# Cross-attention and a top-2 expert layer on one core: experts in groups of two or three tiles, up weights as the stationary operand

## The chip, the cores and the metric

One core of a Trainium2 chip runs the whole program. The metric is the device time of one execution in microseconds, the median of several runs. The profile comes from one execution, whose own time is given beside its span.

## The reference, cut to what matters

Four batches of 512 tokens of width 256, so 2048 tokens. An attention block with a context of 64 rows comes first; its input and the expert layer's are layer-normalised. Then each token goes to 2 of 8 experts:

```python
logits = x_flat @ router_w + router_b
top_w, top_idx = jax.lax.top_k(softmax(logits), 2)
comb = sum(top_w[..., None] * one_hot(top_idx, 8), axis=1)
for e in range(8):
    h = gelu(x_flat @ expert_up[e].T)        # 256 -> 1024
    out_e = h @ expert_down[e].T             # 1024 -> 256
    output = output + comb[:, e:e + 1] * out_e
```

The kernel computes an expert's products only for the tokens that chose it.

## The kernel before

**Precision.** Every operand of a large product is held as a high part (type fp32r) and a low part (value minus high part), and a product is three matmuls: high x high, high x low, low x high (`three`, lines 1218 to 1222). ScalarE makes high parts by an activation, VectorE low parts by a subtraction.

**Stages.** From 0 to about 150 us the attention runs over four batches, with the router of each batch behind it. Experts 0 and 1 get their weights during that time, and their first two tiles of 128 tokens, found in the first three batches, are computed as a pair with code of their own between 150 and 189 us: `up_early` (line 1481, up weights stationary, 256 tokens moving), gelu twice from PSUM (`gelu_early`, 636: into the high part and into a plain buffer), `h_low_early` (1038), `down_early` (1494). Then comes the expert loop.

**The expert loop.** The remaining (token, expert) pairs are sorted into tiles of 128 rows, each of one expert, at least two tiles an expert, in the order of the experts; their number `nt` is known at run time alone. VectorE computes a table (lines 1083 to 1136) with a column per tile: weight buffer, column of row indices, the expert whose weights are to be split during this tile. TensorE turns it (1583), VectorE copies it as integers to `tab` (1140), and every engine reads its registers from there. Per tile:

- GpSimd gathers 128 rows by an indirect DMA into `xr` (`gather`, 438 to 451; the issue is L450) and later accumulates the tile's result into the output by another (`add`, 453 to 461; L460). Each accumulation waits for the one before. A tiny operation (`settle`, L407) stands before each issue.
- TensorE turns the rows (`x_turn_f`, L1547, two transposes of 128 x 128), ScalarE makes the high part (L668), VectorE the low one (L1149).
- Up product (`up_product`, 1558): the rows are the stationary operand, the weights move, 512 columns at a time, 12 matmuls (L1220 to L1222). Its result has tokens on partitions.
- ScalarE applies gelu (L677). TensorE turns the result (`h_turn`, L1555, eight transposes), ScalarE makes its high part (L673), VectorE its low part (L1155).
- Down product (`down_product`, 1570): eight times a matmul over 512 columns (high and low weights side by side, L1577) and one over 256 (L1578). ScalarE scales the low half by the gate (L682), VectorE scales and adds the other (L1162).

TensorE's order is the one written out in `tile` and `next_up` (1594 to 1603): turn the rows of tile t+1, down product of tile t-1, turn the gelu output of tile t, up product of tile t+1. So gelu of one tile lies beside the down product of another. Two tiles make one loop body.

**Weights.** Two weight buffers alternate. SyncE loads the raw weights of an expert (L349, eight pieces of 256 KB) as soon as the ones before have been split (waits on `v_wlo`). The split of the next expert is issued in the first tile of the present one: ScalarE `weights_high` (684; L694 for up, L690 for down, each two of 1024 columns), VectorE `weights_low` (1165; L1178 and L1173). TensorE waits for all four parts of an expert before its up product (1602).

## Time and profile before

| | us |
|---|---|
| median of 3 runs | 420.72 |
| lowest, highest | 417.35, 422.19 |
| the profiled execution | 422.39 |
| its span | 420.6 |

Line numbers such as L1577 are those of the kernel before. PE is TensorE (its matmuls), PEld its weight loads, DVE is VectorE, ACT ScalarE, POOL GpSimd, SP SyncE. Matmuls overlap in the records (a length is longer than the distance to the next start), so their pace is read from start to start. "Idle before" in brackets names what ended an engine's idle time; "issue" means that it waited for nothing that the profile shows. The program's names are those of the memory: `qk_h` and `qk_l` hold the gelu output's parts in the loop, `xnT_h` and `xnT_l` the rows' parts, `x2T` the results.

### The profile page before, as it was taken

The page shows a single profiled execution, that of the slowest core. Times are in us where ns is not written, and L with a number is a line of the kernel's source. Part 1 is how long each engine was busy: PE and PEld are TensorE (multiplying, and loading weights), DVE is VectorE, ACT ScalarE, POOL GpSimd, SP SyncE. Part 2 cuts the span into 40 slices and gives each one's busy share as a digit, 9 for nine tenths or more (in the row PEclk, how much of TensorE's full clock was granted, in tenths as well). Part 3 has the DMA queues.
Part 4 walks back from the last instruction along what each step waited for, and adds up shares of the span by engine and source line. Part 5 has one row for each costly group of instructions (what it writes and reads, how often), then busy time and mean ns, then how long its engine had stood idle before and what let it go on. Part 6 is the DMA issues. An engine that isn't in the chain of part 4 may idle for free.

```text
span 420.6 us, 9003 instructions
## 1 busy us (share of the span) xinstructions
PE 385.4 (92%) x2227; PEld 313.0 (74%) x2228; DVE 240.0 (57%) x691; ACT 195.9 (47%) x357; POOL 164.7 (39%) x253
## 2 busy tenths in 40 slices
PE   8989988988988889898999999999999999999960
PEld 6765675665675469896888888888888888888850
DVE  5674776899799767762337636473723643332320
ACT  3545444343434247334447647474734744443420
POOL 2332121211302031146454655655464464546441
PEclk9989999998999999989999999999999999999996
DMA  8912010410221111642326656564632222222121
GB/s 271 348 48 100 0 52 0 153 50 2 71 81 51 51 54 52 199 100 44 52 40 200 169 144 142 137 175 110 196 81 38 38 40 49 37 39 38 38 38 12
DMA packets 26388, 37.22 MB, mean 88 GB/s; under 512 B 4704, under 2 KB 17440, under 8 KB 26368
## 3 DMA queue, kind: packets, MB, share of 16 engines
q1 hardware_dynamic: 19312, 26.98, 18.9%
q0 software_dynamic: 7056, 9.99, 14.8%
q8 instruction: 10, 0.16, 0.2%
q14 instruction: 10, 0.08, 0.1%
HBM read 27.18 MB, written 9.79 MB: 88 GB/s over the span
## 4 chain that ended last, share of the span: by engine, by line
PE 74%; DVE 11%; SPq 4%; ACT 4%; issue 3%; DMA 2%; POOL 1%; POOLq 0%; DVEq 0%; ACTq 0%
PE bankC L1577 14%; PE bankC L1220 10%; PE bankC L1222 10%; PE bankC L1221 10%; PE bankC L1578 7%; PE bankB L1555 6%; PE bankA L1314 2%; PE bankA L1547 2%; PE bankB L1315 1%; PE bankC L1302 1%; DVE nmax L791 1%; DVE put L956 1%; DMA raw<-down 1%; DVE at_l L822 1%; DVE av L817 1%
## 5 line engine op out<-in xcount | busy, mean ns | idle before, releaser
L1577 PE MATMUL bankC<-dn_w,qk_h 128*128 x256 | 94.4, 407 | 1.2 <-DVE qk_l L1155 1.2
L1578 PE MATMUL bankC<-dn_w,qk_l 128*128 x256 | 71.9, 281 | 0.0
L460 POOL DMA_INDIRECT out<-x2T,idx_s x32 | 51.5, 1610 | 18.6 <-issue 18.6
L1577 PEld LDWEIGHTS bankC<-dn_w,qk_h 128*128 128x128 f32 x256 | 48.2, 188 | 11.6 <-issue 1.4
L1220 PE MATMUL bankC<-up_w,xnT_h 128*128 (+1 forms) x128 | 53.1, 415 | 1.0 <-DVE xnT_l L1149 1.0
L1222 PE MATMUL bankC<-up_w,xnT_l 128*128 (+1 forms) x128 | 50.7, 396 | 0.0
L1162 DVE SCALAR_TENSOR_TENSOR x2T<-bankC,gate,x2T 128x256 f32<-128x256 f32 x32 | 15.4, 482 | 61.7 <-ACT x2T L682 52.9
L1221 PE MATMUL bankC<-up_w,xnT_h 128*128 (+1 forms) x128 | 50.6, 395 | 0.0
L1578 PEld LDWEIGHTS bankC<-dn_w,qk_l 128*128 128x128 f32 x256 | 48.2, 188 | 0.0
L677 ACT ACTIVATE raw<-bankC 128x512 f32<-128x512 f32 x64 | 38.4, 599 | 20.3 <-PE bankC L1222 20.3
L450 POOL DMA_INDIRECT xr<-rows,idx_g x35 | 38.9, 1112 | 19.4 <-issue 19.4
L1155 DVE TENSOR_TENSOR qk_l<-bankB,qk_h 128x512 fp32r<-128x512 f32 x64 | 41.0, 680 | 0.8 <-ACT qk_h L673 0.7
L682 ACT ACTIVATE x2T<-bankC,gate 128x256 f32<-128x256 f32 x32 | 15.1, 470 | 53.8 <-PE bankC L1578 53.8
L407 POOL TENSOR_TENSOR prime<-prime 1x1 f32<-1x1 f32 x67 | 12.3, 183 | 61.6 <-DVE x2T L1162 48.8
L673 ACT ACTIVATE qk_h<-bankB 128x512 fp32r<-128x512 f32 x64 | 34.6, 595 | 0.3 <-PE bankB L1555 0.3
L363 POOL TENSOR_TENSOR rstd<-var,cst 128x2 f32<-128x2 f32 (+2 forms) x10 | 9.6, 957 | 64.0 <-DVE var L855 58.0
L1555 PE MATMUL bankB<-cst,raw 128*128 128x128 f32 x256 | 33.3, 272 | 0.5 <-ACT raw L677 0.5
L1220 PE MATMUL bankC<-qk_h 128*128 128x512 f32 x64 | 27.4, 428 | 4.2 <-ACT nmxT L533 4.1
L1555 PEld LDWEIGHTS bankB<-cst,raw 128*128 128x128 f32 x256 | 29.2, 141 | 2.2 <-ACT raw L677 0.8
L1149 DVE TENSOR_TENSOR xnT_l<-bankA,xnT_h 128x256 fp32r<-128x256 f32 x33 | 13.9, 422 | 28.6 <-ACT xnT_h L668 28.6
L1222 PEld LDWEIGHTS bankC<-up_w,xnT_l 128*128 128x128 f32 x128 | 24.0, 188 | 5.6
L1220 PEld LDWEIGHTS bankC<-up_w,xnT_h 128*128 128x128 f32 x128 | 24.1, 188 | 5.5 <-issue 1.2
(259 smaller groups left out, 824.1 us busy)
## 6 DMA issues: line engine op xcount, KB each, us to landing
xall<-up SPq DMA_DIRECT2D x24, 256.0 KB
xall<-down SPq DMA_DIRECT2D x24, 256.0 KB
rows<-xr SPq DMA_DIRECT2D x4, 528.0 KB, 3.3
raw<-up SPq DMA_DIRECT2D x4, 512.0 KB, 4.7
raw<-down SPq DMA_DIRECT2D x4, 512.0 KB, 5.3
out<-xall SPq DMA_DIRECT2D x4, 512.0 KB, 2.8
xall<-x SPq DMA_DIRECT2D x1, 1536.0 KB, 9.1
cst<-const SPq DMA_DIRECT2D x1, 640.0 KB, 8.1
```

Source lines behind the costliest of these rows:

```text
L450: g.indirect_dma_start(xr[:, ring, :], None, rows, bass.IndirectOffsetOnAxis(idx_g[:, ring:ring + 1], 0), bounds_check=T + P - 1).then_inc ...
L460: g.indirect_dma_start(out, bass.IndirectOffsetOnAxis(idx_s[:, n:n + 1], 0), y[n], None, bounds_check=T + P - 1, compute_op=ALU.add).then_ ...
L673: a.activation(hT_h[:, n * 512:(n + 1) * 512], bankB[n][:, :], ACT.Identity).then_inc(a_fhT, 1)
L677: a.activation(hbuf[:, n * 512:(n + 1) * 512], bankC[:, n, :], ACT.Gelu).then_inc(a_gelu, 1)
L1155: v.tensor_tensor(hT_l[:, o], bankB[n][:, :], hT_h[:, o].bitcast(F32), ALU.subtract)\
L1162: v.scalar_tensor_tensor(out=y[n], in0=bankC[:, 2, 0:D], scalar=gate[:, bass.ds(t, 1)], in1=osb, op0=ALU.mult, op1=ALU.add).then_inc(v_y, 1)
L1220: mm(out_, left_h, right_h, start=first, stop=False)
L1221: mm(out_, left_h, right_l, start=False, stop=False)
L1222: return mm(out_, left_l, right_h, start=False, stop=last)
L1555: last = nc.tensor.transpose(bankB[n][:, m * P:(m + 1) * P], hbuf[:, o:o + P], ident)
L1577: mm(bankC[:, 2, :], hT_h[:, o], wd, start=(m == 0), stop=False)
L1578: last = mm(bankC[:, 2, 0:D], hT_l[:, o], wd[:, 0:D], start=False, stop=(m == KF - 1))
```

## The change

Tiles of one expert go through the loop in groups ("units") of two, and where their number is odd the first group has three. The table has a column per group. A group does the following:

- **Up product** with the weights stationary and the tokens of the whole group moving: 48 matmuls over 256 or 384 columns in four quarters, each into two of four PSUM banks. Its result has features on partitions, so the gelu output isn't turned. The code stands four times, for two or three tiles and for either weight buffer, with a test before each.
- **Gelu** twice per quarter, into the high part and into a plain buffer; VectorE subtracts.
- **Down product** tile by tile, 24 matmuls over 256 columns each; the order is tile 2 (if there), tile 0, then the transposes of the next group's rows (always six), then tile 1. The result is scaled by one VectorE instruction.
- **Weights**: ScalarE and VectorE issue the split in an expert's first group, after the conversion of the next group's rows. The up product waits for two of the four parts, the down product for all.
- **GpSimd** gathers three tiles a group, three groups ahead, in between the accumulations; `add_early(0, 1)` stands behind the first gather.
- **Entry**: the rows of group 0 are turned between the two down tiles of early expert 1. No group is computed before the table has been read. The table's chain on VectorE has some 40 instructions.
- PSUM is divided anew (the names bankB0, bankB1 and bankM become parts of bankC and bankD); buffers of the attention are laid over those of the loop.

The diff, cut to its core (the table's computation, buffer declarations and the old loop's removed lines are left out):

```diff
@@ gpsimd @@
             add_early(0, 0)
-            add_early(0, 1)
...
+            def add(u, ring, nth):
+                gather_index(u + 3, 1 - ring, nth)
...
+                pool.wait_ge(v_y, 2 * u + 3)
+                settle(17)
+                give(ring, 0)
+                fetch(1 - ring, 0)
+                pool.wait_ge(v_y, 2 * u + 4)
+                pool.wait_ge(d_add, 16 * base + 80)
+                settle(18)
+                give(ring, 1)
+                fetch(1 - ring, 1)
+                with pool.If(three > 0):
+                    pool.wait_ge(d_add, 16 * base + 96)
+                    settle(19)
+                    give(ring, 2)
+                fetch(1 - ring, 2)
+
             gather(0, 0, 0, col=2)
+            add_early(0, 1)
             pool.wait_ge(v_tab, 1)
+            nu = pool.value_load(nu_i, min_val=NE, max_val=NU)
+            gather(1, 1, 0)
+            add_early(1, 0)
+            gather(2, 0, 1)
+            add_early(1, 1)
@@ scalar @@
+            def gelu(u, n):
+                for q in range(4):
+                    act.wait_ge(p_up, 4 * u + q + 1)
+                    bank = bankC[:, 2 * (q % 2):2 * (q % 2) + 2, 0:n * P]
+                    a.activation(hT_h[:, 2 * q:2 * q + 2, 0:n * P], bank, ACT.Gelu)
+                    a.activation(hbuf[q][:, :, 0:n * P], bank, ACT.Gelu).then_inc(a_gelu, 1)
...
+            def unit(u):
...
+                x_high_f(u + 1)
                 with act.If(sp_e > 1):
+                    weights_high(other, nraw, 0)
+                    weights_high(other, nraw, 1)
@@ vector @@
+            def unit(u, ring, nth):
...
+                x_low_f(u + 1, 1 - ring, nth)
+                with dve.If(sp_e > 1):
+                    weights_low(sp_e, other, 0)
+                dve.wait_ge(p_dn0, u + 1)
+                dve.wait_ge(d_add, 16 * done + 64)
+                result(ring, 0).then_inc(v_y, 1)
+                with dve.If(sp_e > 1):
+                    weights_low(sp_e, other, 1)
+                dve.wait_ge(p_dn, u + 1)
+                settle(16)
+                with dve.If(three > 0):
+                    result(ring, 2)
+                result(ring, 1).then_inc(v_y, 1)
@@ tensor @@
             down_early(1, 0)
+            x_turn_f(0, 0)
             down_early(1, 1)
...
+            def up_product(u, par, n):
+                for q in range(4):
+                    pe.wait_ge(a_gelu, 4 * u + q + 1)
+                    for m in (2 * q, 2 * q + 1):
+                        w = slice(m * P, (m + 1) * P)
+                        for k in range(KD):
+                            last = three(bankC[:, 2 * (q % 2) + m % 2, 0:n * P], up_w[:, 0, par, k, w],
+                                         up_w[:, 1, par, k, w], xT_h[:, k, 0:n * P], xT_l[:, k, 0:n * P],
+                                         k == 0, k == KD - 1)
                     last.then_inc(p_up, 1)
+            def down_tile(u, par, t, first):
+                out_ = bankD[:, (t + 1) // 2, t // 2 * D:(t // 2 + 1) * D]
                 for m in range(KF):
+                    if first and m % 2 == 0:
+                        pe.wait_ge(v_fhT, 4 * u + m // 2 + 1)
+                    o = slice(t * P, (t + 1) * P)
...
+                    mm(out_, hT_h[:, m, o], w_h, start=(m == 0), stop=False)
+                    mm(out_, hT_h[:, m, o], w_l, start=False, stop=False)
+                    last = mm(out_, hT_l[:, m, o], w_h, start=False, stop=(m == KF - 1))
...
+            nu = pe.value_load(nu_i, min_val=NE, max_val=NU)
+            with pe.Fori(0, NU) as u:
+                with pe.If(nu > u):
+                    word = pe.value_load(w_i[:, bass.ds(u, 1)], min_val=0, max_val=4 * NE - 1)
+                    e, three_, par = word // 4, word // 2 % 2, word % 2
+                    pe.wait_ge(v_wlo, 4 * e + 2)
+                    pe.wait_ge(v_fxT, u + 1)
+                    for n in (2, 3):
+                        for p in range(2):
+                            with pe.If(word % 4 == 2 * (n - 2) + p):
+                                up_product(u, p, n)
+                    pe.wait_ge(v_wlo, 4 * e + 4)
+                    pe.wait_ge(v_y, 2 * u + 2)
+                    with pe.If(three_ > 0):
+                        down_tile(u, par, 2, True)
+                    down_tile(u, par, 0, True).then_inc(p_dn0, 1)
+                    for ring in range(2):
+                        with pe.If(u % 2 != ring):
+                            x_turn_f(ring, (u + 1) // 2)
+                    down_tile(u, par, 1, False).then_inc(p_dn, 1)
```

## Rows read from the trace of the kernel before

**Rows 1.** The page, parts 1, 5 and 6: engines, two GpSimd groups, one store.

```profile
PE 385.4 (92%) x2227; PEld 313.0 (74%) x2228; DVE 240.0 (57%) x691; ACT 195.9 (47%) x357; POOL 164.7 (39%) x253
...
L460 POOL DMA_INDIRECT out<-x2T,idx_s x32 | 51.5, 1610 | 18.6 <-issue 18.6
...
L450 POOL DMA_INDIRECT xr<-rows,idx_g x35 | 38.9, 1112 | 19.4 <-issue 19.4
...
out<-xall SPq DMA_DIRECT2D x4, 512.0 KB, 2.8
```

**Rows 2.** Busy time by window: span, PE, PEld, DVE, ACT, POOL, TensorE's clock, DMA.

```profile
175.00:200.00 25.00, 22.44 (x141) 20.07 (x142) 12.46 (x57) 9.07 (x19) 11.78 (x18) 0.93 0.41 106
...
350.00:375.00 25.00, 25.00 (x140) 21.29 (x139) 9.04 (x20) 10.97 (x23) 13.29 (x23) 1.00 0.25 37
...
179.00:181.00 2.00, 2.00 (x11) 2.00 (x11) 1.16 (x4) 0.96 (x2) 0.00 (x0) 0.53 0.99 307
...
189.00:191.00 2.00, 0.66 (x3) 0.46 (x4) 0.77 (x5) 1.15 (x4) 0.18 (x1) 1.00 0.15 49
```

**Rows 3.** Timeline of PE, one tile of the loop: start, length, line, operation.

```profile
343.06 0.48 PE L1220 MATMUL bankC<-up_w,xnT_h 128*128 x1
...
345.94 0.38 PE L1547 MATMUL bankA<-cst,xr 128*128 128x128 f32 x2
346.07 0.48 PE L1577 MATMUL bankC<-dn_w,qk_h 128*128 x1
346.39 0.28 PE L1578 MATMUL bankC<-dn_w,qk_l 128*128 x1
346.51 0.40 PE L1577 MATMUL bankC<-dn_w,qk_h 128*128 x1
...
348.99 1.03 PE L1555 MATMUL bankB<-cst,raw 128*128 128x128 f32 x8
349.78 0.48 PE L1220 MATMUL bankC<-up_w,xnT_h 128*128 x1
```

**Rows 4.** Timeline of ACT, splits of up weights in the loop.

```profile
220.19 2.01 ACT L694 ACTIVATE up_w<-xall 128x1024 f32 x2 [0.45 <-issue]
...
233.58 2.01 ACT L694 ACTIVATE up_w<-xall 128x1024 f32 x2 [0.41 <-issue]
...
253.70 2.01 ACT L694 ACTIVATE up_w<-xall 128x1024 f32 x2 [0.41 <-issue]
...
327.54 2.01 ACT L694 ACTIVATE up_w<-xall 128x1024 f32 x2 [0.43 <-issue]
```

**Rows 5.** Timelines of PE, ACT and DVE at early expert 1's down product.

```profile
185.17 0.33 PE L1502 MATMUL bankC<-dn_w,qk_h 128*128 128x256 f32 x1
185.35 0.28 PE L1503 MATMUL bankC<-dn_w,qk_h 128*128 128x256 f32 x1
...
188.52 0.28 PE L1504 MATMUL bankC<-dn_w,qk_l 128*128 128x256 f32 x1
...
183.75 0.59 ACT L640 ACTIVATE prob<-bankC 128x512 f32<-128x512 f32 x1
...
184.37 0.69 DVE L1041 TENSOR_TENSOR qk_l<-prob,qk_h 128x512 fp32r<-128x512 f32 x1 [0.72 <-ACT prob L640]
```

**Rows 6.** Timelines of DVE and PE at the loop's entry.

```profile
188.15 0.16 DVE L1136 SCALAR_TENSOR_TENSOR pack<-traw,tsp 128x1 f32<-128x1 f32 x1
...
198.02 0.15 DVE L1147 COPY gate<-xr 128x1 f32 x1 [1.02 <-issue]
...
190.77 0.47 PE L1220 MATMUL bankC<-up_w,xnT_h 128*128 128x512 f32 x1 [1.02 <-DVE xnT_l L1149]
```

**Rows 7.** Timeline of DVE, the low halves of one split.

```profile
221.72 2.37 DVE L1178 TENSOR_TENSOR up_w<-xall,up_w 128x1024 f32 x2 [0.35 <-issue]
```

**Rows 8.** Timeline of ACT, its last instruction of the span.

```profile
408.11 0.47 ACT L682 ACTIVATE x2T<-bankC,gate 128x256 f32<-128x256 f32 x1 [3.70 <-PE bankC L1578]
```

**Rows 9.** DMA queues from 190 us to the end: packets, MB, share.

```profile
q8 instruction: 2, 0.03, 0.1%
```

More of the change, by code:

```diff
@@ L92, in constants @@
     part("tile")[:] = p[:, None]
+    part("tile1")[:] = p[:, None] - 1
     part("tile2")[:] = p[:, None] - 2
+    part("twice")[:] = 2 * p[:, None]
+    part("base")[:] = 2 * p[:, None] - 2
     part("step")[:] = P * np.arange(1, COLS)
@@ new lines, in gather @@
+            def gather(u, ring, nth, col=None):
+                gather_index(u, ring, nth, col)
+                for t in range(3):
+                    fetch(ring, t)
+            def add(u, ring, nth):
+                gather_index(u + 3, 1 - ring, nth)
+                col = pool.value_load(tcol_i[:, bass.ds(u, 1)], min_val=0, max_val=MAPC - 3)
+                base = pool.value_load(tbase_i[:, bass.ds(u + 1, 1)], min_val=0, max_val=NT)
+                three = pool.value_load(w_i[:, bass.ds(u, 1)], min_val=0, max_val=4 * NE - 1) // 2 % 2
+                pool.wait_ge(d_add, 16 * base + 64)
+                g.tensor_copy(idx_s[:, 3 * ring:3 * ring + 3], slot[:, bass.ds(col, 3)]).then_inc(g_si, 1)
+                pool.wait_ge(g_si, u + 1)
+                pool.wait_ge(v_y, 2 * u + 3)
[12 more added lines that the diff above has]
+                fetch(1 - ring, 2)
@@ L730, in _ @@
+            with act.Fori(0, NU // 2) as i:
+                u = 2 * i
+                with act.If(nu > u):
+                    unit(u)
+                    with act.If(nu > u + 1):
+                        unit(u + 1)
         @block.vector
@@ new lines, in _ @@
+            dve.wait_ge(v_table, 17)
+            for one, part, op in ((te1, on, ALU.add), (tb, onb, ALU.max), (tt, ont, ALU.max), (tpar, onf, ALU.add),
+                                  (tprev, onp, ALU.add), (tthree, onq, ALU.add), (todd, ono, ALU.add)):
+                v.tensor_reduce(one[:, :], part[:, :], AX_X, op).then_inc(v_table, 1)
+            dve.wait_ge(v_table, 24)
+            v.tensor_scalar(tone[:, :], tb[:, :], -1.0, c("tile"), ALU.mult, ALU.add).then_inc(v_table, 1)
+            v.tensor_scalar(tlt[:, :], te1[:, :], float(NE) - 0.5, None, ALU.is_lt).then_inc(v_table, 1)
@@ L1201, in _ @@
[L1201 to L1211 removed]
+            nu = dve.value_load(nu_i, min_val=NE, max_val=NU)
@@ L1538, in _, with x_turn_f @@
             up_early(1, 2)
+            def x_turn_f(ring, nth):
+                pe.wait_ge(d_gather[ring], 48 * (nth + 1))
+                for t in range(3):
+                    for k in range(KD):
+                        last = nc.tensor.transpose(bankA[:, k, t * P:(t + 1) * P],
+                                                   xr[:, 3 * ring + t, k * P:(k + 1) * P], ident)
+                last.then_inc(p_fxT, 1)
             up_early(1, 3)
             down_early(1, 0)
+            x_turn_f(0, 0)
@@ new lines, in down_tile @@
+                    o = slice(t * P, (t + 1) * P)
+                    w_h, w_l = (dn_w[:, bass.ds(par, 1), m, part, :].rearrange("p a n -> p (a n)") for part in range(2))
+                    mm(out_, hT_h[:, m, o], w_h, start=(m == 0), stop=False)
+                    mm(out_, hT_h[:, m, o], w_l, start=False, stop=False)
+                    last = mm(out_, hT_l[:, m, o], w_h, start=False, stop=(m == KF - 1))
+                return last
+            pe.wait_ge(v_pack, 1)
+            nc.tensor.transpose(bankM[0:8, 0:NTAB], pack[0:NTAB, :], ident[0:NTAB, 0:NTAB]).then_inc(p_tab, 1)
```

478 lines of the change are left out of this document (179 added, 299 removed).

## Prediction

> **What bounds the kernel now.** I read the page's busy shares first, then the busy time by window, then one tile of the expert loop in TensorE's timeline. TensorE is busy for 92% of the span [rows 1], and in the expert loop for all of it: 25.00 of 25 us at a granted clock of 1.00 (the 2.4 GHz level), with VectorE at 9, ScalarE at 11 and GpSimd at 13 us [rows 2]. So the loop costs what TensorE's own instructions cost, and a wait on another engine costs nothing until it reaches TensorE. The page counts 32 accumulations of a tile's result: 32 tiles pass the loop [rows 1].
>
> One tile in steady state [rows 3], start to start: up product from 343.06 to 345.94 = 2.88; turning the next rows 0.13; down product 346.07 to 348.99 = 2.92; turning the gelu output 0.79; next up product at 349.78. Together 6.71 us (6.72 read off). Each first matmul after transposes costs 0.08 more than its fellows; so a 512-column matmul takes a step of 2.80 / 12 = 0.234, and a 256-column one 0.118 (346.39 to 346.51). 32 x 6.71 = 214.7 us of a 420.6 us span.
>
> **How many groups there will be.** ScalarE splits an expert's up weights during the first tile of the expert before it. The splits start at 220.19, 233.58, 253.70 and 327.54 [rows 4], with two more between the last of these, 20.1 and 40.3 after 253.70 (six in all). Divided by 6.71 these are distances of 2, 3, 3, 3 and 5 tiles. Four tiles come before the first, so experts 0 to 5 have 4, 2, 3, 3, 3, 5 tiles, and 12 are left for experts 6 and 7. In the changed kernel that is 2, 1, 1, 1, 1, 2 groups and 5 or 6 more: I take 13 groups, 7 of two tiles and 6 of three (12 as 5 + 7; as 6 + 6 it would be 14 groups and 0.6 us more).
>
> **Part 1, the matmuls.** Columns per tile stay the same: 48 up matmuls serve 256 columns (a pair) or 384 (three), 24 down matmuls of 256 serve a tile. At 0.118 per 256 columns up is 2.83 and down 2.83 per tile, 5.66 together, against 6.71. What goes is the turning of the gelu output (0.79) with its restart and the small turning of rows: 1.05 x 32 = -33.6. Rows are now turned as six transposes per group: eight took 0.79 [rows 3], so six take 0.6, with the restart 0.65, x 13 = +8.5. The 384-column form is nowhere in the trace; between the 256 and 512 rows it is 0.176. One thing could be better: in the early experts, whose code has exactly this down form, 28 steps from 185.35 to 188.52 took 0.113 each [rows 5], others 0.118. If all 256-column steps were 0.113 it would be -6.8; I take a quarter, -1.7.
>
> **Part 2, the pipeline is gone inside a group.** Before, gelu of one tile lay beside the down product of the tile before. Now down of a group follows its own up. The last up quarter must pass gelu twice (once to the high part, once to the buffer) and VectorE's subtraction before the matmuls of the fourth pair of feature blocks, 18 steps = 2.12 us after down begins. For a pair the early experts show just this: second gelu 183.75 to 184.34, subtraction 184.37 to 185.06, and the matmul at 185.17, whose successor starts 0.18 after it instead of 0.12 [rows 5]: 0.06 lost. For three tiles, ScalarE handles 768 columns: 512 take 0.59, 1024 1.0 [rows 5, 4], so about 0.8 each (0.72 until the next may start); VectorE between 0.69 and 1.19 [rows 5, 7], 0.94. The way is 0.34 (matmul end) + 0.72 + 0.81 + 0.94 + 0.13 in handovers = 2.94, less one step 2.76, against 2.12: a wait of 0.65. Sum 7 x 0.06 + 6 x 0.65 = +4.3 (bounds 0.4 and 8).
>
> **Part 3, weights that come too late.** This is the term that eats the gain. The split of the next expert is issued in the first group of the present one, but in ScalarE's order it stands behind the conversion of the next rows, which waits for the transposes between down tiles 0 and 1. Experts 1 to 4 have one group each, so the very next up product needs these weights. Counted from the end of the transposes (ScalarE's split of 1024 columns, twice, is 2.0): TensorE has one down tile left, 2.8. ScalarE converts the rows until 1.1, starts the split at 1.5 (0.41 idle before it in the rows), VectorE ends its second half 3.9 later (220.19 to 224.09) [rows 4, 7]: 5.4. Behind that wait in TensorE's queue stand the four tests for the copy of the up body, which are exposed here: I take 0.4, the idle time that ScalarE and VectorE show at a test. TensorE restarts at 5.8: a pause of 3.0, x 4 = +12 (bounds 2.0 and 3.6 each). Before, splits had at least two tiles' time. The down weights come 4 us later and down starts 8.5 us after up: covered. SyncE's loads of the next raw weights hang on the same splits, which lie 18 us apart or more against 13.4 now: covered. For experts 5 and 6, which have further groups, no pause arises, but ScalarE is in the split until 5.5 while the first quarter of the next up is ready at 4.6; the third quarter waits for a free bank: 0.9 x 2 = +1.8. Elsewhere the tests have 0.6 us between the rows being ready (2.2) and the end of down (2.8); +0.8 in all.
>
> **Part 4, the clock.** A pause costs more than itself. After the slot matmuls, which wait for VectorE one by one, the clock at 179 to 181 was 0.53, the 1.2 GHz level, and over 175 to 200 the mean was 0.93: 25 x 0.07 = 1.7 us lost by one low stretch [rows 2]. After the pause at 189 to 191 (0.66 of 2 us busy) the clock stayed at 1.00 [rows 2]. So one of two. Four pauses of 3.0: between 0 and +6.8, I take +4.0.
>
> **Part 5, entering the loop.** Before, tiles 0 and 1 needed no table and up began at 190.77 [rows 6]. Now the first rows are turned before down tile 1 of expert 1, for which TensorE is ready at 188.6 less 24 steps of 0.113 = 185.8 [rows 5]. Three gathers must have landed: index ready at about 181, three of 1.1 with 0.55 between them [rows 1], last issued by 186.4 (the early accumulation that stood ahead of them is moved behind), landing about 2 later, an estimate below the 2.8 of a 512 KB store [rows 1]: a pause of 2.4, then 0.65 and 2.7: 191.5. The table chain on VectorE, 185.06 to 188.31 for 26 instructions now [rows 5, 6], gets some 15 more, until 190.2, hidden behind that. Then table transpose, copy, two register loads (0.8 each; VectorE's load with what surrounds it shows 1.02 [rows 6]), and up begins at 194.2: +3.4 (0 to 5).
>
> **Part 6, GpSimd and the end.** A pair costs GpSimd three gathers (1.65 with issue), two accumulations (1.61, 0.58 of issue idle and 0.18 of settle each) and 1.0 of indices [rows 1]: 10.7 us at most, of a group's 12. It just fits, and gathers run a whole group ahead. At the end, the fill and drain of the old pipeline goes: TensorE ended at 408.1 [rows 8], 2.6 after 190.77 + 214.7: -2.6. Two idle gathers (1.65 each) stand behind the last accumulation and reach past its landing (about 2.8): +0.5. ScalarE's scaling of the low half (0.47) falls away there, but result tile 1 is behind a settle.
>
> **Sum.** -33.6 + 8.5 - 1.7 + 4.3 + 12 + 1.8 + 0.8 + 4.0 + 3.4 - 2.6 + 0.5 = -2.6 us. The span becomes 418.0, the profiled execution 422.39 - 2.6 = 419.8; this execution was 1.67 above the median of 420.72, so in the median's frame I predict **418.1 us**. A change within 1% (4.2 us) about equals none.
>
> **Rivals.** *A, faster.* The pauses are short and the clock stays up, and the 0.113 step holds: weights 4 x 2.0, clock 0, steps -6.8 instead of -1.7: 4 + 4 + 5 less, 405. For it: the step exists in the rows for the same product; against: in the same early experts half the stretch ran at 0.118, and the split's length is in the rows. Chance 0.15, with 405 to 412.
>
> *B, slower: the body does not stay with the sequencer.* The old loop brought no code with each round: the instruction queue moved 2 packets from 190 us on, over 15 rounds [rows 9]. The new body holds four copies of the up product, two of the row turning and three down tiles, some 600 instructions with the register ones, about twice the old one. Should each group have to bring code in at the jumps, two fetches a group, each at most what a 512 KB store takes to land (2.8 us [rows 1]) and partly behind queued matmuls, say 0.9 exposed, add 13 x 1.8 = 23 us: 441. It decides against the change from 0.3 us per group on. Against it: the old loop also jumped and no gap shows. Chance 0.12.
> The Trainium skill (Runtime: NRT & Kernel Launch, "Instruction fetch mechanics") says that a taken branch whose target is outside the two-page window forces a fetch before execution goes on, pages being 16 KiB, and also that TensorE has 128 KiB of it. By the first sentence a 38 KB body would refetch in every group, by the second it would stay; the trace so far bears out only that a body of half the size stays.
>
> *C, slower.* Every pause, the two at the loop's entry too, drops the clock (6 x 1.7 = 10.2 instead of 4.0: +6), and the gathers ahead of the loop land 2 us later (+2): 418 + 8 = 426. For it: the 0.53 row; against: the 1.00 after 189. Chance 0.11.
>
> *My forecast* has 0.62, own range 412 to 424. **Chances:** faster by over 1%: all of A and 0.23 of the forecast = 0.38; slower by over 1%: B, most of C and 0.02 = 0.23; within: 0.39. The range that leaves out a tenth at each side: 407 to 430.
>
> **What would show it.** Right: no transposes of the gelu output; up steps of 0.176 and 0.118; four pauses of about 3 us ahead of an up product, released by VectorE's up_w; waits of 0.6 on the subtraction in six groups and hardly any in seven; up of group 0 at about 194; TensorE's last matmul at 405 to 406. Wrong: pauses at every group put down to issue with more packets on the instruction queue (B); pauses released by the row buffers or by the accumulations (GpSimd too slow); TensorE's clock at 0.5 after the first pause and before the loop (C).

## The result, and the profile after

The changed kernel takes 440.51 us (median of 4 runs, 437.64 to 443.04) where the kernel before, on the same chip, takes 420.35 (417.35 to 422.19): a ratio of 1.048 with an interval of 1.042 to 1.053. It is slower, and outside the predicted range of 407 to 430. Its profiled execution took 440.53 us, with a span of 438.8; the forecast for the span was 418.0.

From the page of the changed kernel (engines; TensorE's clock in 40 slices; the chain that ended last; two groups):

```profile
PE 372.1 (85%) x2485; PEld 326.2 (74%) x2486; DVE 241.4 (55%) x669; ACT 181.2 (41%) x283; POOL 178.2 (41%) x209
...
PEclk9999999998999999888999999989999999999955
...
issue 31%; PE 21%; POOL 19%; DVE 10%; POOLq 8%; SPq 4%; ACT 3%; DMA 3%; DVEq 0%
...
L1235 PE MATMUL bankC<-xnT_h,up_w 128*128 128x256 f32 (+1 forms) x240 | 77.2, 322 | 15.7 <-issue 15.7
...
L458 POOL DMA_INDIRECT xr<-rows,idx_g x48 | 52.1, 1086 | 14.7 <-issue 14.4
```

Three things are to be seen beside [rows 1]. TensorE is busy for 372 us instead of 385: the arithmetic did get cheaper. Its share of the span fell from 92% to 85%: it waits. And the chain that ended last is no longer TensorE's: it has 21% of it, against 19% on GpSimd and 31% "issue". In the kernel before it had 74%:

```profile
PE 74%; DVE 11%; SPq 4%; ACT 4%; issue 3%; DMA 2%; POOL 1%; POOLq 0%; DVEq 0%; ACTq 0%
```

The gathers (48 instead of 35) cost 1.09 each as before (1.11).

TensorE's waits from 190 to 416 us (us in total, times, the longest):

```profile
PE bankC L1235 <- issue: 15.7, 7, 3.1
PE bankD L1587 <- DVE hl L1166: 3.7, 8, 0.6
PE bankD L1587 <- issue: 3.2, 1, 3.2
```

15.7 us in seven waits ahead of an up product, eight short ones on VectorE's low part of the gelu output, and one of 3.2 ahead of a down product. One by one:

**The weight pauses.** TensorE in the group of expert 1 (start, length, line, operation):

```profile
232.62 0.87 PE L1558 MATMUL bankA<-cst,xr 128*128 128x128 f32 x6
...
236.06 0.28 PE L1589 MATMUL bankD<-dn_w,hl 128*128 x1
239.29 0.44 PE L1235 MATMUL bankC<-xnT_h,up_w 128*128 128x384 f32 x1 [2.96 <-issue]
239.57 0.34 PE L1236 MATMUL bankC<-xnT_l,up_w 128*128 128x384 f32 x1
```

ScalarE, then VectorE, in the same group:

```profile
233.52 0.81 ACT L687 ACTIVATE xnT_h<-bankA 128x768 fp32r<-128x768 f32 x1 [2.81 <-PE bankA L1558]
234.23 2.00 ACT L713 ACTIVATE up_w<-xall 128x1024 f32 x2
```

```profile
234.37 0.96 DVE L1161 TENSOR_TENSOR xnT_l<-bankA,xnT_h 128x768 fp32r<-128x768 f32 x1 [2.41 <-ACT xnT_h L687]
...
235.87 2.37 DVE L1186 TENSOR_TENSOR up_w<-xall,up_w 128x1024 f32 x2 [0.46 <-issue]
```

The rows are turned at 232.62, ScalarE converts them at 233.52, starts the split at 234.23, and VectorE ends the second half at 238.24, 1.05 before TensorE starts again at 239.29. The last down matmul starts at 236.06. The same stands at 257.8, 281.1 and 304.2. From the start of the last down matmul to that of the next up product the four gaps are 3.23, 3.39, 3.13 and 3.41 long, 12.7 us in all once a step is taken off each; the prediction had 12. The 384-column matmul has a step of 0.175 (8.55 us for an up product of 48, with a slower first one; forecast 0.176).

**The clock.** Busy time by window of the changed kernel (span, PE, PEld, DVE, ACT, POOL, TensorE's clock, DMA share, GB/s):

```profile
193.00:197.00 4.00, 4.00 (x23) 4.00 (x22) 0.69 (x1) 1.10 (x3) 3.08 (x4) 0.57 0.31 88
...
205.00:210.00 5.00, 5.00 (x38) 5.00 (x36) 0.85 (x1) 0.81 (x1) 0.18 (x1) 0.80 0.24 26
239.00:244.00 5.00, 4.71 (x27) 4.71 (x28) 3.08 (x6) 1.69 (x3) 4.35 (x3) 1.00 0.90 269
...
261.00:266.00 5.00, 4.85 (x19) 4.86 (x20) 2.37 (x6) 0.96 (x2) 4.00 (x3) 0.66 0.86 274
```

The first up product behind a pause ran at a granted clock of 1.00 (from 239), the one from 261 at 0.66 over its first 5 us. Two of the four up products behind a pause took 10.06 instead of 8.55: 3.0 us together (forecast 4.0). The very first up product, at 192.32 behind a wait of 2.9, had a low stretch too: the clock was at 0.57 from 193 to 197, and the product took 7.3 us where the last one, also of two tiles, takes 5.8.

**A pause that the prediction doesn't have.** TensorE behind the very first up product of the loop:

```profile
199.53 0.28 PE L1237 MATMUL bankC<-xnT_h,up_w 128*128 128x256 f32 x1
202.97 0.38 PE L1587 MATMUL bankD<-dn_w,hh 128*128 x1 [3.16 <-issue]
```

The instruction queue q8 moves two packets in the whole time from 190 us on, as before [rows 9]. The queues in 199 to 203 us (packets, MB, share):

```profile
q8 instruction: 2, 0.03, 3.0%
```

Both packets fall into the pause, so I read it as a fetch of code: once in the loop, not in every group; e3 below tries this. The clock was at 0.80 from 205 to 210, behind the pause, and the down tile took 4.48 instead of 2.95.

**GpSimd's end.** GpSimd through the tenth group (two tiles) and at the end of the last one:

```profile
376.78 0.18 POOL L413 TENSOR_TENSOR prime<-prime 1x1 f32<-1x1 f32 x1 [0.23 <-POOL idx_g L449]
378.86 0.18 POOL L478 COPY idx_s<-slot 128x3 int32 x1 [1.89 <-issue]
...
380.10 2.03 POOL L463 DMA_INDIRECT out<-av,idx_s  x1 [0.61 <-issue]
382.44 1.26 POOL L458 DMA_INDIRECT xr<-rows,idx_g  x1 [0.31 <-issue]
384.50 0.18 POOL L413 TENSOR_TENSOR prime<-prime 1x1 f32<-1x1 f32 x1 [0.81 <-DMA out<-av,idx_s]
385.25 1.58 POOL L463 DMA_INDIRECT out<-av,idx_s  x1 [0.57 <-issue]
387.14 1.06 POOL L458 DMA_INDIRECT xr<-rows,idx_g  x1 [0.30 <-issue]
388.51 1.01 POOL L458 DMA_INDIRECT xr<-rows,idx_g  x1 [0.31 <-issue]
...
389.96 0.18 POOL L413 TENSOR_TENSOR prime<-prime 1x1 f32<-1x1 f32 x1 [0.23 <-POOL idx_g L449]
...
421.89 0.18 POOL L478 COPY idx_s<-slot 128x3 int32 x1 [1.91 <-issue]
...
423.10 1.65 POOL L463 DMA_INDIRECT out<-x2T,idx_s  x1 [0.68 <-issue]
...
428.78 1.60 POOL L463 DMA_INDIRECT out<-x2T,idx_s  x1 [1.56 <-issue]
```

VectorE's last two results of the program:

```profile
414.32 0.48 DVE L1171 TENSOR_SCALAR x2T<-bankD,gate 128x256 f32<-128x256 f32 x1
...
415.70 0.48 DVE L1171 TENSOR_SCALAR x2T<-bankD,gate 128x256 f32<-128x256 f32 x1
```

The last results are ready at 414.80 and 416.18, but their accumulations are issued at 423.10 and 428.78; the span ends 10.0 after the second. In the kernel before, the last accumulation was issued 2.4 us after TensorE's last matmul had begun; now it is 13.6. From the settle at 376.78 to that at 389.96 a group of two takes GpSimd 13.2 us and waits in none of it for another engine: 1.89 "issue" ahead of the store index (three register loads, lines 474 to 476 of the changed kernel), gathers of 1.26, 1.06 and 1.01, and 0.81 for an accumulation to land. From 330 us on GpSimd never waits for TensorE or VectorE.

The 13.6 have two parts. TensorE's turnings at 322.74 and at 411.69 (the last) are 89.0 us apart, GpSimd's settles that follow them, at 324.74 and 419.79, 95.0: its backlog grew from 2.0 to 8.1. From its last settle to its last accumulation are another 9.0, where TensorE has 3.5 from its last turning to its last matmul. So a part is GpSimd's rate, and a part is the length of its chain in the last group.

### The profile page after: what moved, and what is told of

Same layout as the page of the kernel before. It is cut to its first block, busy times and chain, and to the rows that moved or that the text cites. A ratio compares the mean times of both kernels' runs of the same rounds, so it can differ in the third digit from the quotient of the medians.

```text
span 438.8 us, 8485 instructions
## 1 busy us (share of the span) xinstructions
PE 372.1 (85%) x2485; PEld 326.2 (74%) x2486; DVE 241.4 (55%) x669; ACT 181.2 (41%) x283; POOL 178.2 (41%) x209
## 4 chain that ended last, share of the span: by engine, by line
issue 31%; PE 21%; POOL 19%; DVE 10%; POOLq 8%; SPq 4%; ACT 3%; DMA 3%; DVEq 0%
POOL xr L458 9%; POOL out L463 4%; POOL prime L413 3%; PE bankC L1235 3%; PE bankC L1237 2%; PE bankC L1236 2%; PE bankA L1329 2%; POOLq L446 2%; PE bankC L1330 2%; POOLq L475 2%; POOLq L476 1%; DVE nmax L799 1%; PE bankC L1317 1%; DVE put L964 1%; DMA raw<-down 1%
## 5 line engine op out<-in xcount | busy, mean ns | idle before, releaser
L1235 PE MATMUL bankC<-xnT_h,up_w 128*128 128x256 f32 (+1 forms) x240 | 77.2, 322 | 15.7 <-issue 15.7
L1587 PE MATMUL bankD<-dn_w,hh 128*128 x256 | 75.3, 294 | 6.9 <-DVE hl L1166 3.7
L1236 PE MATMUL bankC<-xnT_l,up_w 128*128 128x256 f32 (+1 forms) x240 | 75.5, 315 | 0.0
L1237 PE MATMUL bankC<-xnT_h,up_w 128*128 128x256 f32 (+1 forms) x240 | 75.5, 314 | 0.0
L1588 PE MATMUL bankD<-dn_w,hh 128*128 x256 | 73.1, 286 | 0.0
L1589 PE MATMUL bankD<-dn_w,hl 128*128 x256 | 72.8, 284 | 0.0
L701 ACT ACTIVATE hh<-bankC 128x512 fp32r<-128x512 f32 (+1 forms) x52 | 36.2, 697 | 65.1 <-PE bankC L1237 65.1
L1235 PEld LDWEIGHTS bankC<-xnT_h,up_w 128*128 128x128 f32 x240 | 47.4, 197 | 17.9 <-issue 17.7
L1587 PEld LDWEIGHTS bankD<-dn_w,hh 128*128 128x128 f32 x256 | 49.0, 191 | 8.9 <-issue 8.9
L1589 PEld LDWEIGHTS bankD<-dn_w,hl 128*128 128x128 f32 x256 | 49.1, 192 | 0.0
L1588 PEld LDWEIGHTS bankD<-dn_w,hh 128*128 128x128 f32 x256 | 49.0, 192 | 0.0
L1237 PEld LDWEIGHTS bankC<-xnT_h,up_w 128*128 128x128 f32 x240 | 47.5, 198 | 0.0
L1236 PEld LDWEIGHTS bankC<-xnT_l,up_w 128*128 128x128 f32 x240 | 47.5, 198 | 0.0
L1161 DVE TENSOR_TENSOR xnT_l<-bankA,xnT_h 128x768 fp32r<-128x768 f32 x14 | 13.4, 957 | 51.7 <-ACT xnT_h L687 51.7
L687 ACT ACTIVATE xnT_h<-bankA 128x768 fp32r<-128x768 f32 x14 | 11.4, 812 | 61.8 <-PE bankA L1558 61.8
L1166 DVE TENSOR_TENSOR hl<-raw,hh 128x512 fp32r<-128x512 f32 (+1 forms) x26 | 21.2, 814 | 23.0 <-ACT raw L702 23.0
L1235 PE MATMUL bankC<-hh 128*128 128x512 f32 x64 | 26.8, 419 | 4.1 <-ACT nmxT L558 4.0
```

What stands on the lines that cost most here:

```text
L701: a.activation(hT_h[:, 2 * q:2 * q + 2, 0:n * P], bank, ACT.Gelu)
L1161: v.tensor_tensor(xT_l, bankA[:, :, 0:TRI], xT_h.bitcast(F32), ALU.subtract).then_inc(v_fxT, 1)
L1166: v.tensor_tensor(hT_l[:, 2 * q:2 * q + 2, 0:n * P], hbuf[q][:, :, 0:n * P], hT_h[:, 2 * q:2 * q + 2, 0:n * P].bitcast(F32), ALU.subtract) ...
L1235: mm(out_, left_h, right_h, start=first, stop=False)
L1236: mm(out_, left_h, right_l, start=False, stop=False)
L1237: return mm(out_, left_l, right_h, start=False, stop=last)
```

## The experiments

A table first, since its columns are what the experiments are about: where TensorE's last matmul starts, where the last accumulation is issued, and the span, each of the profiled execution; the ratios are to the kernel before on the same chip. The kernel before was measured again beside the experiments, with medians of 418.9 (e1 to e4), 419.15 (e5 to e8) and 420.1 (e9 to e11); so a difference of medians from different rows is good to a microsecond or two only, and the ratios are the safer comparison.

| kernel | median us | ratio, 95% | last matmul | last accumulation | span |
|---|---|---|---|---|---|
| before | 420.35 | | 407.7 | 410.1 | 420.6 |
| changed | 440.51 | 1.048 (1.042 to 1.053) | 415.2 | 428.8 | 438.8 |
| e1 split first | 424.06 | 1.014 (1.008 to 1.020) | 398.3 | 409.0 | 419.0 |
| e2 GpSimd shorter | 434.39 | 1.034 (1.025 to 1.042) | 418.6 | 423.8 | 434.8 |
| e3 order of copies | 437.72 | 1.047 (1.040 to 1.055) | 411.3 | 424.7 | 434.7 |
| e4 = e1 + e2 | 420.18 | 0.999 (0.994 to 1.003) | 402.5 | 407.5 | 418.5 |
| e5 = e1 + e2 + e3 | 415.66 | 0.986 (0.977 to 0.996) | 400.4 | 405.5 | 416.6 |
| e6 turn first | 419.29 | 0.997 (0.993 to 1.001) | 397.7 | 409.1 | 419.1 |
| e8 = e6 + e2 | 411.65 | 0.976 (0.965 to 0.986) | 394.6 | 398.1 | 409.2 |
| e7 = e6 + e2 + e3 | 405.52 | 0.966 (0.958 to 0.973) | 390.3 | 393.7 | 404.8 |
| e9 = e6 + loads of e2 | 413.23 | 0.986 (0.978 to 0.993) | 393.0 | 398.4 | 408.4 |
| e10 = e7 + e1 | 410.29 | 0.975 (0.968 to 0.982) | 394.5 | 398.0 | 409.0 |
| e11 filled pauses | 433.94 | 1.028 (1.017 to 1.039) | 412.4 | 422.0 | 432.0 |

Single profiled executions differ by some 4 us ahead of the loop already (the first row indices are ready between 176.9 and 181.3 us), so the medians and ratios carry the verdicts and the profiles the places. The profiled execution of e5 was the slowest of its four, at 418.31.

### e1: the weights' split ahead of the rows' conversion

```diff
# ScalarE
-                x_high_f(u + 1)
                 with act.If(sp_e > 1):
                     weights_high(other, nraw, 0)
+                x_high_f(u + 1)
+                with act.If(sp_e > 1):
                     weights_high(other, nraw, 1)
# VectorE
-                x_low_f(u + 1, 1 - ring, nth)
                 with dve.If(sp_e > 1):
                     weights_low(sp_e, other, 0)
+                x_low_f(u + 1, 1 - ring, nth)
```

> Edit: ScalarE and VectorE issue the split of the next expert's up weights before the conversion of the next rows, not after it. Theory W (the four pauses of 3.2 us before the up products of experts 2 to 5 come from that order): all four go, and with them one or two low-clock stretches, so TensorE's last matmul comes 13 to 16 us earlier than 415.4. Theory G (GpSimd, 13.2 us a pair and 16.5 a three by its own chain, sets the end): the span falls by less than TensorE's end does, to about 428, because GpSimd still has 7 x 13.2 + 6 x 16.5 = 191 us to do after 204; its lag behind TensorE at the end grows. If TensorE alone set the end the span would fall by the same 13 to 16, to 423 to 426.

Measured: 16.5 us less than the changed kernel (3.3% by the ratios, which is 14). TensorE's last matmul comes 16.8 earlier. Its waits ahead of up products from 203 us on, first in the changed kernel, then here:

```profile
PE bankC L1235 <- issue: 12.8, 6, 3.1
```

```profile
PE bankC L1236 <- issue: 2.3, 6, 0.5
```

The four gaps shrank to 0.5 to 0.8, which is 10.5 us, and with them went the slow up products behind two of them, 3.0. Another 2.6 of the 16.8 lie ahead of the second group, 1.5 of it because the clock stayed at 1.00 in the first up product; the edit doesn't touch that stretch. Theory W holds. Of theory G the lag holds: GpSimd still issues the last accumulation 10.6 after the last matmul. Its sum of 428 for the span doesn't: the span is 419.0 in this profile and 422.3 in the run at the median, no longer than the 423 to 426 that I had for TensorE alone. GpSimd's work starts from TensorE's turnings (it waited 0.39 us for one as late as 370.60), so it came earlier as well.

### e2: GpSimd's chain made shorter

```diff
-                gather_index(u + 3, 1 - ring, nth)
                 col = pool.value_load(tcol_i[:, bass.ds(u, 1)], ...)
                 base = pool.value_load(tbase_i[:, bass.ds(u + 1, 1)], ...)
                 three = pool.value_load(w_i[:, bass.ds(u, 1)], ...) // 2 % 2
+                with pool.If(nu > u + 2):
+                    gather_index(u + 3, 1 - ring, nth)
...
-                fetch(1 - ring, 0)
+                with pool.If(nu > u + 2):
+                    fetch(1 - ring, 0)
```

and the same test around the other two gathers: the register loads go ahead of the waits, and six of the nine gathers for groups that don't exist go (42 gathers instead of 48).

> Edit on GpSimd alone: its three register loads of a group stand before the index and the waits of the gather, and the gathers of groups that do not exist are left away in the last groups. Theory G (the last 23.4 us after TensorE's last matmul, 12.5 before, are GpSimd's lag): TensorE's end stays at 415 and the span falls by 7 to 10 us, to 429 to 432. Rival theory (the longer tail is the landing of the last accumulations and the end of the program, whatever GpSimd did before): span within 2 us of 438.8.

Measured: 6.1 us less than the changed kernel, somewhat under the 7 to 10 expected. TensorE ended 3.4 later in this profile: the up product of group 0 began at 194.29, two microseconds late, and three of the four up products behind a pause took 10.1, not two. The distance from the last matmul to the last accumulation fell from 13.6 to 5.1, which the rival theory (a tail that doesn't depend on GpSimd's work before) doesn't allow.

### e3: the order of the four copies of the up product

```diff
-                    for n in (2, 3):
-                        for p in range(2):
+                    for n in (3, 2):
+                        for p in (1, 0):
                             with pe.If(word % 4 == 2 * (n - 2) + p):
```

> Edit: the four copies of the up product stand in the reverse order, so that group 0 (two tiles, buffer 0) uses the last and not the first. Theory F (code fetch: the 3.2 us pause after the first up product is the jump over three copies not yet loaded): the pause after up(0) vanishes and a wait of 2 to 4 us comes before up(0) instead; total within 2 us. Rival (the pause after up(0) is something else, a wait for VectorE or the clock): it stays at 3 us in its place.

TensorE's waits from 190 to 210 us in e2, which has the changed kernel's order of copies:

```profile
PE bankD L1591 <- issue: 3.2, 1, 3.2
PE bankC L1239 <- issue: 2.9, 1, 2.9
```

and in e3:

```profile
PE bankC L1235 <- issue: 4.4, 2, 3.9
```

Group 0 uses the copy for two tiles and buffer 0, the first of four in the changed kernel and the last of four here. The wait ahead of the up product is 3.9 instead of 2.9, and the 3.2 behind it is gone: the two packets of q8 arrive between 194 and 199.5 us, while the up product runs. A net 2.2 us, plus the clock (down tile 0 took 3.2 instead of 4.5). I had expected the wait to move as a whole; about a third of it did.

The order does a second thing: it also sets which copy the tests reach first. TensorE's waits ahead of the four late up products, from 230 us on, first in the changed kernel, then in e3:

```profile
PE bankC L1235 <- issue: 12.1, 4, 3.1
```

```profile
PE bankC L1235 <- DVE up_w L1186: 9.9, 4, 2.7
```

The copies for three tiles are tested first here, and the four waits are 0.3 to 0.8 shorter, 2.2 us together. Against that, low clock cost 4.3 us in two of these up products (11.34 and 10.09 long) where it cost 3.0. TensorE's last matmul comes 3.9 earlier, and the accumulation lag stays at 13.4. The median fell by 2.8, the ratio by 0.1%: in the time the edit alone isn't shown to do anything.

### e4 and e5: the edits together

> The edits of e1 and e2 together. By theories W and G together TensorE ends at about 400 and GpSimd, relieved by 1 to 2 us a group, ends 12 to 16 us behind: span 412 to 418, a ratio to the kernel before of 0.98 to 0.995. If the two effects only add (no shared chain): 438.8 - 10 - 9 = 420.

e4 equals the kernel before. Its 20.3 us against the changed kernel are somewhat less than e1's and e2's gains added (16.5 + 6.1), and the gain is short of what I had for a shared chain: a span of 418.5 and a ratio of 0.999 where I expected 412 to 418 and 0.98 to 0.995.

> The early split of the up weights, the shorter GpSimd chain and the reversed order of the four copies of the up product, all three. Theory (three causes, each with its own share: the weight pauses, GpSimd's chain, and one jump over the copies that TensorE has not yet executed, with the slow clock that follows it): the early split with the shorter chain gave 420.2 us; the reversed order takes away the 3.7 us pause after up product of group 0 and the slow down product behind it (5.28 instead of 2.83), at most 6 us, of which up to 2 come back as a later start of that up product; so 415 to 417 us, and 0.985 to 0.995 of the kernel before. Rival (GpSimd's chain alone sets the end, so what TensorE gains at group 0 is lost at the tail): 419 to 421, with a tail (last matmul to the span's end) that grows from 15.8 to 19 us or more.

e5 gains 4.5 more than e4, in the range the theory gave; it is faster than the kernel before by 1.4%.

### e6: the rows turned ahead of the first down tile

```diff
+                    for ring in range(2):
+                        with pe.If(u % 2 != ring):
+                            x_turn_f(ring, (u + 1) // 2)
                     pe.wait_ge(v_wlo, 4 * e + 4)
                     pe.wait_ge(v_y, 2 * u + 2)
                     with pe.If(three_ > 0):
                         down_tile(u, par, 2, True)
                     down_tile(u, par, 0, True).then_inc(p_dn0, 1)
-                    for ring in range(2):
-                        with pe.If(u % 2 != ring):
-                            x_turn_f(ring, (u + 1) // 2)
                     down_tile(u, par, 1, False).then_inc(p_dn, 1)
```

> The changed kernel with only the turning of the next rows moved from between down tiles 0 and 1 to ahead of the first down tile. Theory: the six transposes (0.6 us) fill the wait for the last gelu quarter (0.71 in each of six groups of three tiles), and the conversion of the rows and with it the split of the weights comes one or two down tiles earlier: the pauses ahead of an up product fall from 3.1 to 3.4 us to about 1 in the group of two tiles and to nothing in the three groups of three; TensorE would end some 15 us earlier, near 400. The whole is then held by GpSimd's chain as with the early split alone, 423 to 426 us. Rival (the gathers, which GpSimd issues two groups ahead, do not land early enough for the earlier turn): pauses of over 1 us stand ahead of the transposes, released by the gathers' queue, TensorE ends at 405 or later, and the time stays above 428.

TensorE and ScalarE in the group of expert 1, to be read beside the same group of the changed kernel above:

```profile
231.08 0.82 PE L1558 MATMUL bankA<-cst,xr 128*128 128x128 f32 x6
...
238.03 0.44 PE L1235 MATMUL bankC<-xnT_h,up_w 128*128 128x384 f32 x1 [0.36 <-issue]
```

```profile
231.77 0.59 ACT L702 ACTIVATE raw<-bankC 128x512 f32<-128x512 f32 x1
232.25 0.82 ACT L687 ACTIVATE xnT_h<-bankA 128x768 fp32r<-128x768 f32 x1
232.94 2.02 ACT L713 ACTIVATE up_w<-xall 128x1024 f32 x2
```

The transposes stand directly behind the up product, ScalarE's conversion directly behind the last gelu, and the split behind that, at 232.94, 5.1 before TensorE starts the next up product. Turning and down take 6.95 from 231.08 to 238.03, of which 0.65, from the last down matmul at 237.38, is the gap; the gaps ahead of the three later up products are 0.5 to 0.8. The waits on the gelu output are gone in all six groups of three: their 72 down steps follow the transposes without a gap. No wait for a gather stands among TensorE's waits in the loop. One statement moved gives 21.2 us, more than e1, and the time fell below the 423 to 426 that I expected of it; GpSimd's lag is 11.4 still. GpSimd waits for TensorE or VectorE for the last time at 237.45, so from there on its own chain alone sets when results are added.

### e7, e8, e9: how much of it is GpSimd, and how much the order of copies

> As the last one without the reversed order of copies, so that the pair tells what the order is worth when GpSimd's chain is short. Theory: the pause of over 3 us after the first up product and the slow stretch behind it stand in this one and not in the other: 3 to 5 us more than the other, 415 to 419. Rival (the jump only moves, and the end is held by GpSimd): the two agree within 1 us.

> The turn ahead of the down tiles, the shorter GpSimd chain and the reversed order of copies; the splits stay behind the rows' conversion as in the changed kernel. Theory: as all three edits with the early split (415 to 417), less the gelu wait of the six groups of three (6 x 0.6 = 3.6), plus one pause of about 1: 411 to 415 us. Rival (gathers too late for the earlier turn, or the weight split still late): pauses ahead of the transposes or of the up products, 417 or more.

e8 came out 7.6 below e6, e7 another 6.1 below e8 and 3.4% below the kernel before. Both are below what I expected, the difference between them above it, though their two intervals overlap. In the profiles the loop, from its first to its last matmul, takes 203.4 in e8 and 198.0 in e7. Of these 5.4 us some 3.3 lie ahead of the second group, where the fetch was, against the 1.0 that e7 waits longer ahead of the loop; the other 2.2 lie behind, mostly where groups of three follow one another: the gaps ahead of these are 0.5 to 0.8 in e8 and 0.1 to 0.3 in e7, whose tests reach the copies for three tiles first. With GpSimd out of the way, what TensorE gains reaches the end. The page of e7, the chain that ended last:

```profile
PE 71%; DVE 10%; issue 5%; SPq 4%; ACT 3%; DMA 2%; POOL 2%; DVEq 0%; POOLq 0%
```

TensorE has 71% of the chain, near the 74% of the kernel before. GpSimd in its last group:

```profile
388.41 0.18 POOL L413 TENSOR_TENSOR prime<-prime 1x1 f32<-1x1 f32 x1 [0.84 <-DVE x2T L1175]
...
393.73 1.57 POOL L463 DMA_INDIRECT out<-x2T,idx_s  x1 [0.61 <-issue]
```

It waits for VectorE's result again (0.84 at 388.41), and the last accumulation is issued 3.5 after the last matmul starts.

```diff
-                gather_index(u + 3, 1 - ring, nth)
                 col = pool.value_load(tcol_i[:, bass.ds(u, 1)], ...)
                 base = pool.value_load(tbase_i[:, bass.ds(u + 1, 1)], ...)
                 three = pool.value_load(w_i[:, bass.ds(u, 1)], ...) // 2 % 2
+                gather_index(u + 3, 1 - ring, nth)
```

> The turn ahead of the down tiles, as the kernel that gave 419.29 us (and 411.65 with the whole shorter GpSimd chain), with only the first half of the GpSimd edit: its three register loads issued before the index of the next gather and its landing waits, the idle gathers kept. Theory (the loads stand exposed with 1.9 us a group, the idle gathers with 1.4 us in a group of two): the idle of 1.9 us put down to issue ahead of the copy of the store index goes or is covered, a group of two costs GpSimd about 11.5 us, and more than half of the 7.6 us between the two comes back: 413 to 416 us. Rival (the idle gathers are what holds the chain): 417 to 420.

e9 is e6 with this edit. It has the loads alone moved, and its median has 6.1 of the 7.6 between e6 and e8; by the ratios it is 1.1 of 2.1%. The lag behind TensorE's last matmul falls from 11.4 (e6) to 5.4, and to 3.5 in e8. GpSimd in it, from one settle behind the gather index to the next of the same kind:

```profile
380.05 0.18 POOL L413 TENSOR_TENSOR prime<-prime 1x1 f32<-1x1 f32 x1 [0.23 <-POOL idx_g L449]
...
390.97 0.20 POOL L449 COPY idx_g<-slot 128x3 int32 x1
391.40 0.18 POOL L413 TENSOR_TENSOR prime<-prime 1x1 f32<-1x1 f32 x1 [0.23 <-POOL idx_g L449]
391.57 0.18 POOL L478 COPY idx_s<-slot 128x3 int32 x1
```

380.05 to 391.40 is 11.35 us for a group of two where the changed kernel takes 13.2, and the store index follows at once. So the three register loads, 1.9 us a group, make the larger part of what the lag lost. How the time divides between them and the idle gathers is within the two intervals.

### e10 and e11

> The kernel that gave 405.52 us (turn ahead of the down tiles, shorter GpSimd chain, reversed copies) with the early split of the up weights added. Theory: no pause ahead of an up product is left for the split to shorten, and its copy now delays the conversion of the rows by 2 us in seven groups, which the down tiles cover: 404 to 407, no difference. Rival (the split's lateness still costs in the group of two tiles of expert 1): 1 us or so less, with the gap ahead of the up product of the fourth group gone.

e10's median is 4.8 above e7's and above the 404 to 407 that I expected. It was measured at another time, when the kernel before took 420.1 instead of 419.15; the ratios are 0.975 (0.968 to 0.982) and 0.966 (0.958 to 0.973). In the two profiles the loop from its first to its last matmul takes 198.7 and 198.0; the rest of the difference stands ahead of it (row indices ready at 180.83 and 177.62). So in the loop the early split shows no gain once the turn is first; why this kernel, and e5 too, got the indices late wasn't found.

```diff
                     e, three_, par = word // 4, word // 2 % 2, word % 2
+                    with pe.If(u > 2):
+                        with pe.If(u < 7):
+                            keep_busy(0, 12)
                     pe.wait_ge(v_wlo, 4 * e + 2)
```

> The changed kernel with 12 idle matmuls of 512 columns (2.8 us) ahead of the weights' wait in the four groups whose up product waits for weights, so that TensorE works through most of the pause while the weights come as late as before. Theory (a pause of 3 us costs also a lower clock behind it): the granted clock stays up, and no up product of three tiles takes longer than 8.6 us (two of four took 10.06); TensorE's last matmul comes about 3 us earlier, 1 to 4 of which show in the time, since GpSimd's chain holds the end: 437 to 440. Rival (the longer up products have another cause than the idle before them): 10.06 stands in two of the four again, 440 or more.

e11 is the test of the clock. The windows at the first 5 us of the second and third up product behind a pause:

```profile
259.00:264.00 5.00, 4.59 (x27) 4.59 (x27) 3.21 (x7) 1.57 (x3) 4.21 (x3) 1.00 0.92 293
...
281.00:286.00 5.00, 4.94 (x28) 4.95 (x29) 3.49 (x7) 1.94 (x3) 4.13 (x3) 1.00 0.91 265
```

Both have a clock of 1.00 where the changed kernel had 0.66, and all four up products take 8.53 to 8.55. The weights come as late as before. Behind an unfilled pause the slow kind came in two of four in the changed kernel, in three of four in e2 and in two of four in e3; with the pause filled in none of four. So the low clock comes from TensorE's idleness, as far as four cases can tell, and its price in the changed kernel is the 3.0 us. The median fell by 6.6, more than the 1 to 4 expected: in the profile 2.8 of it are TensorE's end and 4.0 GpSimd's lag (9.6 instead of 13.6). What made the lag shrink wasn't tried.

## Why the prediction was wrong, step by step

Against the forecast's span of 418.0 the profile has 20.8 us more. 9.8 of it lie in TensorE's end (415.3 instead of 405 to 406) and 11 behind it, on GpSimd.

- **Part 6, "It just fits", is the step that failed.** It counted 10.7 us at most for a group of two; the chain takes 13.2, and TensorE's own group of two 12.5 (390.21 to 402.69), so it doesn't fit. What it left out is in the rows above: three register loads of 0.6 each behind the gather index, in series, and the landing of the accumulation, for which the next waits (0.8 to 0.9 idle after the gather between them). It also compared a rate with a rate and left out the latency at the end: from GpSimd's last settle to its last accumulation are 9.0 us, where TensorE has 3.5 left from its last turning. The rest of the 13.6 is the backlog of 8.1. e1 (TensorE 16.8 earlier, lag still 10.6), e2 (lag 5.1) and e9 show it.
- **Rival B was right in kind, once instead of 26 times, and the sum had nothing for it.** The code is fetched at the first pass: 3.2 us, with both packets of the instruction queue inside the pause, and 1.5 of low clock behind it. In the twelve groups that follow q8 moves nothing. The 441 of this rival lies next to the result, and by another mechanism; the agreement is an accident. e3 shows that the order of the copies moves the fetch beside the up product. The Trainium skill (Runtime: NRT & Kernel Launch, "Instruction fetch mechanics") has a fetch at each taken branch out of a two-page window, and 128 KiB for TensorE. The trace agrees with the second after the first pass: q8 moves nothing in twelve groups.
- **Part 3, the weights: right.** 12.7 for 12. The split's chain was read about right; VectorE ended 0.4 earlier than I had it, and from there to TensorE's start, where the tests stand, it is 1.05 instead of 0.4; e3, which reaches the copies for three tiles first, takes some 0.5 of it away. e1 and e6 each bring the gaps down to 0.5 to 0.8. What the prediction missed is that one statement's place causes them.
- **Part 2, the gelu wait: right.** Gaps of 0.81 to 0.83 less the step of 0.12, so 0.71 where 0.65 was forecast, in the groups of three alone.
- **Part 4, the clock: right for the weight pauses** (3.0 for 4.0, after two of four; its own "one of two" would give 3.4), and missing for group 0, whose up product and first down tile each lost 1.5. Rival C priced every pause with it, the two at the loop's entry too: of its six, three were followed by a low clock, 4.5 us where it had 10.2.
- **Part 1, the matmuls: step 0.1195** and neither 0.118 nor 0.113. With 1104 matmuls of 256 columns that is 1.7, and 1.7 more for the credit that I took on the early experts' step: 3.4 us. What makes the step is open. The 384-column form was right.
- **Part 5, entering the loop: 192.32** instead of 194.2, 1.9 better; the gathers had landed at 185.6, a pause of 1.0 instead of 2.4.

The TensorE side adds up as the pause in group 0 +3.3, low clock in group 0 +3.1, steps +3.4, weight pauses +0.7, gelu +0.4, clock behind the weight pauses -1.0, entry -1.9: +8.0 of 9.8. The rest I haven't placed; changes from one kind of matmul to another cost 0.1 to 0.3 each.

## What to carry to other kernels

When one engine's work is regrouped so that it gets shorter, the engine that "just fits" beside it needs its chain counted from a timeline, register loads and landings included, and its latency at the end as well as its rate. Where a result of one engine starts a chain on two others (turn, convert, split), look for the earliest place in the issue order, because six transposes of 0.6 us, placed one or two tiles later, cost 21 us here, and their move also filled another wait. In a loop whose body holds several copies, try their order: here, with the copy of the first pass last, what has to be fetched came beside its matmuls, and the copies for three tiles, which mostly stood behind the late weights, were tested first.

## What the runs showed of the hardware

- A register load on GpSimd costs about 0.63 us in series (1.89 for three) where it stands behind a wait, against 0.18 for the small copy of indices next to it. Issued ahead of the wait, in e9, the three cost next to nothing.
- An accumulating indirect DMA occupied GpSimd for 1.6 us, up to 2.4. Two of one group were issued 4.6 to 5.7 us apart as a rule, and 7.9 to 8.3 in five groups (as 239.98 to 247.99), beside loads of raw weights (269 GB/s from 239 to 244); that the loads are the cause wasn't tried.
- A first jump over code that TensorE hadn't executed went with a pause of 3.2 us and two packets, 0.03 MB in all; in the changed kernel no later gap put down to issue was longer than 0.8, those of the weights apart.
- After pauses of 2.6 to 3.5 us the granted clock sometimes fell to the lower level for a part of the next product (a mean of 0.66 over the 5 us from 261) and sometimes stayed at 1.00: seven of twelve fell in the changed kernel, e2 and e3; with matmuls on zeros in the pause none of four did.
